# Weight preparation interleaved with the scan stage of a gated-scan and ternary feed-forward layer

**Trace summary.** The page is one execution under the profiler, slowest core; times in us unless marked ns, Lnnn a source line. Parts: engine busy times, 40 slices in busy tenths (PEclk is TensorE's granted clock), DMA queues, the critical chain, the costliest instruction groups (busy, mean ns, idle before and its releaser), DMA issues.

```text
span 7657.2 us, 44842 instructions; the slowest of 8 cores (7569.5 to 7657.2 us)
## 1 busy us (share of the span) xinstructions
PE 2155.0 (28%) x9490; PEld 1009.4 (13%) x9490; DVE 2817.1 (37%) x4901; ACT 396.1 (5%) x676; POOL 713.4 (9%) x673
## 2 busy tenths in 40 slices
PE   0022222222200000000000035555555555555552
PEld 0012211221100000000000012222222222222220
DVE  2344334433421113111311136444544554444441
ACT  1101101110000000000000000000000000000000
POOL 0000000000011110111011101111111111111111
PEclk9966666666655555555555567777777777777766
DMA  3111111111221213111311132333333333333324
GB/s 85 52 40 38 39 39 40 38 41 37 80 67 45 54 51 106 48 45 47 119 45 47 48 117 76 89 88 89 91 91 91 88 91 88 90 90 91 91 82 116
DMA packets 685097, 538.14 MB, mean 70 GB/s; under 512 B 532208, under 2 KB 532240, under 8 KB 682784
## 3 DMA queue, kind: packets, MB, share of 16 engines
q1 hardware_dynamic: 661760, 461.78, 22.3%
q0 software_dynamic: 23072, 73.50, 3.2%
HBM read 356.60 MB, written 109.05 MB: 61 GB/s over the span
## 4 chain that ended last, share of the span: by engine, by line
SPq 29%; DVE 25%; DMA 20%; PE 10%; issue 8%; POOL 4%; ACT 3%; DVEq 1%; ACTq 0%; POOLq 0%
SPq L576 12%; SPq L289 12%; DMA pqs<-scr_pqF 4%; POOL pqstage L275 3%; PE pb L824 3%; PE pb L828 3%; PE pb L734 2%; DMA pbuf<-wdown 2%; DVE qg L529 2%; DMA pbuf<-wup 2%; DMA pbuf<-wgate 2%; DMA qcm<-scr_acc 2%; DVE x_grp L272 2%; DVE x_grp L270 2%; SPq L414 2%
## 5 line engine op out<-in xcount | busy, mean ns | idle before, releaser
L824 PE MATMUL pb<-wqg,xqF_t 128*128 128x512 bf16 x2048 | 906.0, 442 | 798.3 <-DMA xqF_t<-scr_xqT 760.7
L734 PE MATMUL pb<-wdr,pqs 128*128 128x512 bf16 x2048 | 659.2, 457 | 1382.3 <-DMA pqs<-scr_pqF 1048.2
L828 PE MATMUL pb<-wqu,xqF_t 128*128 128x512 bf16 x2048 | 889.0, 434 | 0.0
L462 PE MATMUL pb<-wqu,wqg 128*128 128x256 bf16 x3072 | 385.7, 287 | 1478.3 <-DMA wqu<-scr_xn 1478.3
L268 DVE TENSOR_SCALAR qt<-pbuf,wsc 128x512 f32<-128x512 f32 x192 | 98.0, 510 | 1559.4 <-DMA pbuf<-wdown 527.3
L275 POOL TENSOR_TENSOR pqstage<-x_grp 128x512 bf16<-128x512 f32 x192 | 264.2, 1376 | 4147.0 <-DVE x_grp L272 4147.0
L848 DVE SCALAR_TENSOR_TENSOR pbuf<-pb,dvecs,epi 128x512 f32<-128x512 f32 x256 | 192.2, 751 | 1015.7 <-ACT epi L838 1006.8
L462 PEld LDWEIGHTS pb<-wqu,wqg 128*128 128x128 bf16 x3072 | 309.5, 103 | 1531.6 <-issue 1481.8
L501 PE MATMUL pb<-scal,ones_sb 128*1 128x1 f32 x6 | 0.6, 163 | 1688.1 <-DVE scal L532 1688.1
L734 PEld LDWEIGHTS pb<-wdr,pqs 128*128 128x128 bf16 x2048 | 202.1, 107 | 1747.8 <-issue 1619.5
L824 PEld LDWEIGHTS pb<-wqg,xqF_t 128*128 128x128 bf16 x2048 | 231.6, 113 | 1147.7 <-issue 991.7
(11 more groups left out here) (93 smaller groups left out, 2185.0 us busy)
## 6 DMA issues: line engine op xcount, KB each, us to landing
wdr<-scr_wdT SPq DMA_DIRECT2D x512, 256.0 KB, 3.0
pbuf<-wdown SPq DMA_DIRECT2D x64, 512.0 KB, 4.6
pbuf<-wgate SPq DMA_DIRECT2D x64, 512.0 KB, 4.0
pbuf<-wup SPq DMA_DIRECT2D x64, 512.0 KB, 4.2
scr_pqF<-pqstage POOLq DMA_DIRECT2D x64, 512.0 KB, 4.1
pqs<-scr_pqF SPq DMA_DIRECT2D x1024, 32.0 KB, 2.7
pbuf<-x SPq DMA_DIRECT2D x32, 512.0 KB, 3.4
x_grp<-x SPq DMA_DIRECT2D x32, 512.0 KB, 6.4
```

Of the source, the lines that this page charges most:

```text
L462: e.matmul(o, l, r, start=st, stop=sp),
L734: e.matmul(o, l, r, start=st, stop=sp),
L824: e.matmul(o, l, r, start=st, stop=sp),
L828: e.matmul(o, l, r, start=st, stop=sp),
```

**Old kernel.**

| | us |
|---|---|
| median of 3 executions (7618.88 to 7635.44) | 7631.48 |
| the profiled execution, its own time | 7659.49 |
| its span (slowest core, 7) | 7657.2 |
| scan groups | about 290 to 2045 |
| weight preparation | about 2049 to 4450 |
| VectorE busy over the span | 2817.1 |
| TensorE matmuls busy over the span | 2155.0 |

**Reference program.**

```python
def _weight_quant(w):
    scale = 1.0 / jnp.clip(jnp.mean(jnp.abs(w)), 1e-05)
    return jnp.clip(jnp.round(w * scale), -1.0, 1.0) / scale
# _act_quant: per row, scale = 127 / max|x|, round, clip to -128..127, divide
def _bitlinear(x, w):
    return jnp.einsum('bsi,oi->bso', _act_quant(x), _weight_quant(w))

xn = _layernorm(x, axis=-1)
# scan branch: three 1024x1024 products, then a linear scan along the tokens
x_scan = sigmoid(xn @ Wg + bg) * tanh(xn @ Wv + bv)
a = 0.001 + 0.998 * sigmoid(xn @ Wd + bd)
h = _linear_scan(x_scan, a)
# feed-forward branch: w_gate, w_up are 4096x1024, w_down is 1024x4096
ffn = _bitlinear(silu(_bitlinear(xn, w_gate)) * _bitlinear(xn, w_up), w_down)
out = x + h + ffn
```

**Patch.** The preparation is cut into 291 items: for each matrix 32 mean items (one load, one reduction over 1024 columns, one addition to a running sum), one item that makes the scale, and 64 quantising items, two to a chunk. After the scan of each column block m of 1 to 7, a pump takes the next two items (m up to 4) or three. What is left after the last group follows there. The transposes of a chunk are queued on SyncE at the start of the item that follows the chunk's second half, the stores one item later. The ternary subtraction goes from GpSimd to VectorE, the staging of ternary chunks has two slots instead of four, and the transposes count on four semaphores of their own.

```diff
+        def p_flush():
+            pend, Pst["pend"] = Pst["pend"], []
+            for f in pend:
+                f()
+        def p_load(src_ap):
+            slot = Pst["ld"] % 4
...
+            op("y", lambda e, o=wchunk[slot], i_=src_ap: e.dma_start(out=o, in_=i_),
+               sem=LP[slot], inc=16, wait=g)
+            return slot, wv(LP[slot])
...
+        def mk_mean(mat, src_ap, mi):
+            def emit(profile):
+                p_flush()
+                slot, ldw = p_load(src_ap)
...
+                op("v", lambda e, i_=wchunk[slot], o=rtmp:
+                   e.tensor_reduce(o, i_[:], AX.X, OP.add,
+                                   apply_absolute_value=True), wait=(ldw,))
...
+                       e.tensor_tensor(o, a, rtmp, OP.add))
...
+        def p_xpose(li, vmark, gdst, mat):
+            xw = [vmark]
+            if li % 8 == 0 and Pst["xbig_st"] is not None:
+                xw.extend(Pst["xbig_st"])
...
+            for j in range(8):
+                op("y", lambda e, i_=qtmp4(2 + li % 2, j * 128, 128),
+                   o=xbig[:, j * 1024 + cb:j * 1024 + cb + 128]:
+                   e.dma_start_transpose(o, i_), sem=sem, inc=16,
+                   wait=tuple(xw) if j == 0 else ())
...
+        def mk_quant(mat, src_ap, li, pc, gdst):
+            def emit(profile):
+                p_flush()
+                if pc == 0:
+                    slot, ldw = p_load(src_ap)
...
+                w0 = [(SA, SA.n)]
+                if pc == 0:
+                    w0.append(Pst["chunk_ld"][(mat, li)])
+                    xg = Pst["slot_xp"].get(li % 2)
+                    if xg is not None:
+                        w0.append(xg)
+                op("v", lambda e, a=wchunk[slot][:, pc * 512:(pc + 1) * 512],
+                   sv=wsc[:, swcol[mat]:swcol[mat] + 1], o=tq[:, 0:512]:
+                   e.tensor_scalar(o, a, sv, None, OP.mult), wait=tuple(w0))
+                op("v", lambda e, a=nhalf[:, 0:512], b=tq[:, 0:512], o=b1b[:, 0:512]:
+                   e.tensor_tensor(o, a, b, OP.is_gt))
+                op("v", lambda e, a=tq[:, 0:512], b=phalf[:, 0:512], o=b2b[:, 0:512]:
+                   e.tensor_tensor(o, a, b, OP.is_gt))
+                op("v", lambda e, a=b1b[:, 0:512], b=b2b[:, 0:512],
+                   o=qtmp4(2 + li % 2, pc * 512, 512):
+                   e.tensor_tensor(o, a, b, OP.subtract))
+                if pc == 1:
+                    vd = wv(V)
+                    Pst["slotmark"][slot] = vd
+                    Pst["pend"].append(
+                        lambda l2=li, v2=vd: p_xpose(l2, v2, gdst, mat))
+            return emit
...
                 scan_marks[m] = wv(V)
+                if m >= 1:
+                    prep_pump(2 if m <= 4 else 3, "early" if m <= 4 else "late")
...
+        while prep_cur["i"] < len(prep_items):
+            prep_items[prep_cur["i"]]("late")
+            prep_cur["i"] += 1
```

More of the change, by code:

```diff
@@ L151, in build_program @@
                  "SW1", "SW2", "SW3", "GC",
-                 "SA", "SX", "SW", "SP", "SP2", "SO0", "SO1", "SXT0", "SXT1"]
+                 "SA", "SX", "SW", "SP", "SP2", "SO0", "SO1", "SXT0", "SXT1",
+                 "PD0", "PD1", "PD2", "PD3"]
         sems = {n: SemC(n) for n in names}
@@ L165, in build_program @@
         SXT = [sems["SXT0"], sems["SXT1"]]
+        PD = [sems[f"PD{j}"] for j in range(4)]
         SO = [sems["SO0"], sems["SO1"]]
@@ L336, in build_program, with qtmp4 @@
                                           qcm[:, 64:64 + NT], OP.mult))
+        def qtmp4(cc, c0, w):
+            return pqstage[:, cc * D + c0:cc * D + c0 + w]
+        Pst = {"slotmark": {}, "slot_xp": {}, "xbig_st": None, "pend": [],
+               "ld": 0, "st": {}, "chunk_slot": {}, "chunk_ld": {}}
+        def p_flush():
[4 more added lines that the diff above has]
+            slot = Pst["ld"] % 4
+            Pst["ld"] += 1
+            g = Pst["slotmark"].get(slot)
+            if g is None:
+                g = (wv(V), wv(S))
+            else:
+                g = (g,)
+            op("y", lambda e, o=wchunk[slot], i_=src_ap: e.dma_start(out=o, in_=i_),
+               sem=LP[slot], inc=16, wait=g)
+            return slot, wv(LP[slot])
@@ new lines, in build_program @@
+        runpair = {"d": (scal[:, 4:5], scal[:, 5:6]),
+                   "g": (scal[:, 6:7], scal[:, 7:8]),
+                   "u": (dvecs[:, 0:1], dvecs[:, 1:2])}
+        rtmp = dvecs[:, 2:3]
+        swcol = {"d": 4, "g": 0, "u": 2}
+        def mk_mean(mat, src_ap, mi):
+            def emit(profile):
+                p_flush()
+                slot, ldw = p_load(src_ap)
+                ra, rb = runpair[mat]
+                src_run, dst_run = (ra, rb) if mi % 2 == 0 else (rb, ra)
+                op("v", lambda e, i_=wchunk[slot], o=rtmp:
+                   e.tensor_reduce(o, i_[:], AX.X, OP.add,
+                                   apply_absolute_value=True), wait=(ldw,))
+                if mi == 0:
+                    op("v", lambda e, o=dst_run: e.tensor_copy(o, rtmp))
+                else:
+                    op("v", lambda e, a=src_run, o=dst_run:
+                       e.tensor_tensor(o, a, rtmp, OP.add))
+                Pst["slotmark"][slot] = wv(V)
+            return emit
@@ new lines, in mk_scal @@
+        def mk_scal(mat, sw_col, dw_col, inv_n):
+            incol = runpair[mat][0]
+            def emit(profile):
+                p_flush()
+                op("t", lambda e, i_=incol: e.matmul(pb[6][0:1, 0:1], ones128[:], i_,
+                   start=True, stop=True), sem=T, inc=1, wait=(wv(V),))
+                op("v", lambda e: e.tensor_copy(tin1[0:1, 0:1], pb[6][0:1, 0:1]),
+                   wait=(wv(T),))
+                op("v", lambda e: e.tensor_scalar(tin1[0:1, 1:2], tin1[0:1, 0:1],
+                                                  inv_n, None, OP.mult))
+                op("v", lambda e: e.tensor_scalar(tin1[0:1, 2:3], tin1[0:1, 1:2],
+                                                  1e-5, None, OP.max))
+                op("v", lambda e: e.reciprocal(tin1[0:1, 3:4], tin1[0:1, 2:3]))
+                op("v", lambda e: e.reciprocal(tin1[0:1, 4:5], tin1[0:1, 3:4]))
+                for srcc, col in ((3, sw_col), (4, dw_col)):
+                    op("t", lambda e, i_=tin1[0:1, srcc:srcc + 1]:
+                       e.matmul(pb[6][:, 1:2], onesT[:], i_, start=True, stop=True),
+                       sem=T, inc=1, wait=(wv(V),))
+                    op("v", lambda e, o=wsc[:, col:col + 1]:
+                       e.tensor_copy(o, pb[6][:, 1:2]), wait=(wv(T),))
+            return emit
@@ new lines, in build_program @@
+        pd_state = {"n": 0, "marks": []}
+        def p_xpose(li, vmark, gdst, mat):
+            xw = [vmark]
+            if li % 8 == 0 and Pst["xbig_st"] is not None:
+                xw.extend(Pst["xbig_st"])
+            n = pd_state["n"]
+            pd_state["n"] += 1
+            sem = PD[n % 4]
+            if n - 4 >= 0:
+                xw.append(pd_state["marks"][n - 4])
+            cb = (li % 8) * 128
+            for j in range(8):
[3 more added lines that the diff above has]
+                   wait=tuple(xw) if j == 0 else ())
+            pd_state["marks"].append(wv(sem))
+            Pst["slot_xp"][li % 2] = pd_state["marks"][-1]
+            if li % 8 == 7:
+                gm = tuple(pd_state["marks"][-8:])
+                Pst["pend"].append(
+                    lambda gmm=gm, l2=li: p_store_cb(l2, gmm, gdst, mat))
@@ new lines, in p_store_cb, with emit @@
+        def p_store_cb(li, gmarks, gdst, mat):
+            g8 = li // 8
+            for j in range(8):
+                op("y", lambda e, i_=xbig[:, j * 1024:(j + 1) * 1024],
+                   o=gdst(g8, j):
+                   e.dma_start(out=o, in_=i_), sem=SWs[j % 4], inc=16,
+                   wait=gmarks if j == 0 else ())
+            Pst["xbig_st"] = tuple(wv(s4) for s4 in SWs)
+            if g8 == 3:
+                Pst["st"][mat] = Pst["xbig_st"]
+        def mk_quant(mat, src_ap, li, pc, gdst):
+            def emit(profile):
+                p_flush()
+                if pc == 0:
+                    slot, ldw = p_load(src_ap)
+                    Pst["chunk_slot"][(mat, li)] = slot
+                    Pst["chunk_ld"][(mat, li)] = ldw
+                slot = Pst["chunk_slot"][(mat, li)]
+                tq, b1b, b2b = ((qcm, qg1, sg_slab) if profile == "early"
+                                else (qt, qnd, sg_slab))
+                w0 = [(SA, SA.n)]
[17 more added lines that the diff above has]
+                    Pst["slotmark"][slot] = vd
+                    Pst["pend"].append(
+                        lambda l2=li, v2=vd: p_xpose(l2, v2, gdst, mat))
+            return emit
@@ new lines, in build_program @@
+        gd_d = lambda g8, j: scr_wdT[g8 * D + j * 128:g8 * D + (j + 1) * 128, :]
+        gd_g = lambda g8, j: scr_wgT[j * 128:(j + 1) * 128, g8 * 1024:(g8 + 1) * 1024]
```

(32 more changed lines are left out.)

**Outcome.** New time over old: 0.943, so faster.

The changed kernel takes 7197.7 us (median of 8, 7183.8 to 7208.3) beside 7632.2 us for the kernel before on the same chip: ratio 0.943, interval 0.9415 to 0.9445. The forecast was 7200 with 7080 to 7340 as range.

What follows compares the result with a forecast made beforehand. Two successive stages, neither arithmetic-bound, with preparation a serial load-quantise-transpose cycle. Terms of 1500, 210, 195 and about 60 us make 1965 in place of 2395, a 430 us gain: 7200 us forecast, range 7080 to 7340.

Steps and rivals of the forecast that it cites:

- The cycle of load, quantising and transposes: Weight preparation: the serial cycle stays, transposes queued ahead of the next load, about 20 us a chunk with subtraction on VectorE.
- A group with 8.5 chunks: Scan groups: the column-block loop grows from 37 to about 185 us, by 147 us; 10.2 such groups add 1500 us.
- About 23 us of a 37 us loop: Scan group's column-block loop: about 23 us of its 37 us is hidden in waits for transposes and load.
- 99 mean and scale items: Preparation items moved into the scan groups: their loads can run ahead, and they add about 210 us.
- The 9.5 chunks left for the end: After the last scan group: the 9.5 chunks not taken into groups take 195 us.
- Sixty microseconds: Interleaved preparation: stores and the waits on the accumulator stores add about 60 us.
- The sum: Preparation's added time after the change: 1965 us in place of 2395, a gain of 430 us.
- hidden column-block work: Scan groups: a column block's 3 us of VectorE work falls into the wait for transposes and load; named as the gain.
- The way to the other side: Scan groups: hiding fails, SyncE queues everything, a chunk costs 25 us rather than 17, ending about 7850 us; slower given 0.05.

**Why the prediction was right.**

**The main cause.** The kernel gained 434 us, 5.7%, from two sources of equal size. Taking up the preparation into the scan groups gave about 219 us: with all its items put behind the last group the kernel took 0.9717 of the time before, with them interleaved 0.943. The other 216 us come from the new form of the preparation, which needs no interleaving. They are about the sum of three parts: the ternary subtraction on VectorE (96 us when put into the kernel before alone), a mean pass with one reduction a chunk (13 and 19 us less for the two matrices that were read, so some 50 for three), and stores queued behind the next load (48 to 64 us, when put back ahead of it). That makes 194 to 210 us, an estimate, since the parts were measured in different kernels. The gain was not more because the preparation keeps its serial cycle: SyncE issues a chunk's eight transposes (10.0 us), only then the next chunk's load (about 4.2 us to land), and VectorE waits for it 14.5 us before its 6 us of work. Exchanging the two in SyncE's queue, the load first, cut the cycle from 20 to 23 us to 10.8 us where nothing else is queued, and the kernel to 0.8373 of the time before, with VectorE's busy time in a group the same, 85.8 us. So the order in the queue, and no engine's rate, held the gain down.

**Point by point.**

- The cycle of load, quantising and transposes was said to stay, at about 20 us. It measured 20.1 us in series and mostly 20.5 or 23.2 us in a group. Right.
- A group with 8.5 chunks was to grow by 147 us, from 110 to 257. The eight such groups took 256 to 269 us, 262.4 on average, so 152.5 us more. Right within 4%. The four that begin with a chunk's first half took 257.3 us, the number forecast; the four that begin with a second half took 267.6 us, because more of their column blocks fall between the two halves of a chunk, where the 2.8 us of VectorE work delay the transposes and are not hidden: in two groups one behind the other, two long cycles of 23 us against five of 23 to 25. The prediction did not see this.
- About 23 us of a 37 us loop were to be hidden in the waits. By the average group it is 18.5 us: 110 us for the group plus 8.5 x 20.1 us of serial cycles is 281, less the 262.4 measured. For 10.2 groups that is about 190 us of the 219 that interleaving gave. The rest fits the mean and scale items, by the same reckoning some 233 us in series and 187 in the groups, an estimate (all behind the last group they took 2163 us with the chunks, less 96 cycles of 20.1).
- 99 mean and scale items were to cost about 210 us, some 2.1 us each. The groups grew by 1743 us in all (3495 less 1752); less 86.5 chunks at 17.9 us, 187 are left for these items, 1.9 us each. Right within about a tenth, but their price is uneven. Two groups with 17 mean items grew by 23 us, 1.4 us an item, with loads queued ahead; the first group, with the same 17 items, grew by 43 us. There each of the first four loads waits for all VectorE work that stands ahead of it in the program, the reduction before it included: SyncE waited 23 us for the ends of two column blocks before these loads, and VectorE 4 to 6 us for each load.
- The 9.5 chunks left for the end were to take 195 us. From the first transposes after the last group (3797.9) to the issue of the last stores (3990.9) it is 193 us, and 203 us from that group's end to the reload of the prepared weights. Right.
- Sixty microseconds were put down for stores and for waits on the accumulator stores. They are inside the 152.5 us a group and the 203 us already, so this term counted them twice.
- The sum, 1965 us in place of 2395, compares with 1946 us by the trace: 1556 in the groups for chunks, 187 for mean and scale items, 203 behind them. It is this close in part by luck: the groups took 56 us more than their term and the end 8 more, the mean items 23 less, and the 60 us were not there.
- The prediction named hidden column-block work as what is gained. That step is half of it. It had the subtraction's microsecond, worth 96 us. It did not name the cheaper mean pass, which in series took 82 us to the first transposes instead of 101 for one matrix, nor that the stores of every eighth chunk are now queued behind the next load instead of ahead of it, worth 48 to 64 us. Its sum held these only because it priced each item in its new form.
- The way to the other side, SyncE becoming the queue for all at 25 us a chunk, did not come. A chunk cost a group 17.9 us (152.5 divided by 8.5).

The Trainium skill, page "DMA: Bandwidth & Descriptors", section "Rules for kernel authors", advises to issue a DMA early and wait on its semaphore late. The exchanged order agrees, with 0.8373 against 0.943. The Trainium skill, page "Advanced Engine Details and Errata", section "X-Bar Transpose (TRN2)", says that transpose DMAs are as fast as regular ones. For transposes of 128x128, issued one by one, this trace differs: eight of them, 32 KB each, hold SyncE for 10.0 us, while a load of 512 KB lands in 4.2 us; the measurement decides. Whether the issue or the transfer holds SyncE is not shown.

**What to carry to other kernels.**

Work moved under another stage brings its own latencies along: what is gained is only what fits into its waits, here 18.5 us of a group, and it has to stand behind the instruction that restarts the cycle, not ahead of it: groups that differ in this alone took 257.3 and 267.6 us. Before interleaving, look at what is queued ahead of the next load on the issuing engine. Here an exchange of two calls was worth 0.106 of the time before, nearly four times what the interleaving gave.

**What the runs showed of the hardware.**

A transpose DMA of 128x128 bf16 holds SyncE for about 1.22 or 1.25 us, and which of the two depends on the core. In the traces of the kernel before, the changed kernel, the one without interleaving and the one with the subtraction alone, eight in a row mostly take 9.8 us on cores 1, 3, 5 and 7 and 10.0 us on cores 0, 2, 4 and 6, a few single ones up to 1 us more. The slowest core, which the rows show, was 7 before and 0 after, so the 0.2 us between their rows are no effect of the change. In the kernel before, on core 6 and on core 7:

```profile
3175.99 10.02 SPq L576 DMA_TRANSPOSE wqu<-pqstage  x8
```

```profile
3177.35 9.79 SPq L576 DMA_TRANSPOSE wqu<-pqstage  x8
```

In the loop over the column blocks of a scan group the granted TensorE clock was 0.92 of full speed before and 0.58 after, near the upper and near the lower of its two levels (2.4 and 1.2 GHz). Over all the scan groups it went from 0.66 to 0.58. The columns are stretch, length, busy time and count of PE, PEld, DVE, ACT and POOL, granted clock, DMA share and GB/s, first before, then after:

```profile
1028.00:1065.00 37.00, 28.11 (x208) 21.78 (x208) 17.65 (x48) 11.38 (x24) 0.00 (x0) 0.92 0.04 16
```

```profile
1190.00:1387.90 197.90, 35.04 (x208) 25.63 (x208) 61.23 (x116) 11.38 (x24) 0.00 (x0) 0.58 0.16 46
```

TensorE stood idle 0.3 to 1.4 us between column blocks before, and up to 20 us after. A block's 24 matmuls took 4.1 to 4.5 us instead of 2.8, and the matmuls of the scan 334 ns on average instead of 287. They run while VectorE quantises or SyncE issues transposes for 10 us; what the lower clock cost in all was not tried. In the feed-forward stage the clock is 0.74 against 0.76, with the same 3188 us.
